# Causal mask of the second attention pass: a select by GpSimd on the exponentials instead of mask products on TensorE

### Which function is being tuned?

```python
mask = jnp.triu(jnp.ones((T, T), dtype=bool), k=1)
std_attn = softmax(jnp.where(mask, -inf, q @ k.T * scale))      # per head
std_out = std_attn @ v
geo_attn = softmax(jnp.where(mask, -inf, read_lines @ J_write.T * inc_scale))
geo_out = geo_attn @ geo_v
combined = (1 - gate) * std_out + gate * geo_out
# Mamba, run beside it: h = exp(delta * A) * h + delta * B * x1 ; y = sum over 16 states of h * C
```

### Which lines change?

The mask matrix causalT and its products in the second pass are gone; the first pass keeps its mask. After the three exponentials of a group, GpSimd sets to zero those with a key after the query, with two selects over four 128x128 diagonal blocks each; TensorE's product with the values waits for them. The order of steps on every engine is written anew: GpSimd gets 64 steps t (8 per sequence), TensorE has 191 steps w where it had 203, and many of them stand ahead of the first sequence.

```diff
     "pool": """
-        xppppcppppccnppffpmpcuuuuuuuuuuuuuuuucnoplpplffpmcuuuuuuuuuuuuuuuucnolppplffpuuuuuuuuuuuuucmuucu
...
+        xppppcpppcpttttttttcnppffppcmuututuuutuututuuutuuttucunopplpffclmpuuuutuuttuutuuuttuutuuuutcnolpp
...
@@ gpsimd
+            def future(f):
+
+                for g in range(8):
+                    yield
+                    pool.wait_ge(p_exp, f * 24 + 3 * g + 3)
+                    for part in (probs[:, g % 3, 0:4 * T].rearrange("p (c k n) -> p c k n", k=2, n=P)[:, :, 0],
+                                 probs[:, g % 3, 4 * T:6 * T].rearrange("p (c n) -> p c n", n=P)):
+                        last = G.affine_select(out=part, in_=part, compare_op=ALU.is_ge, fill=0.0, base=0,
+                                               pattern=[[0, 4], [1, P]], channel_multiplier=-1)
+                    last.then_inc(p_causal, 1)
@@ tensor, weigh(g)
-                    pe.wait_ge(p_exp, f * 24 + 3 * g + 3)
+                    pe.wait_ge(p_causal, f * 8 + g + 1)
@@ tensor, second pass
                         for k in range(2):
                             h = hd[2 * i + k]
-                            mm(ps_s[:, n % 3, k * T:(k + 1) * T], stack[0:R, 2 + a, h, 0:P], stack[0:R, a, h, :],
-                               start=(k == 0), stop=False)
-                        last = mm(ps_s[:, n % 3, :].rearrange("p (h q n) -> p h q n", q=2, n=P)[:, :, 0], ident_bf[:],
-                                  causalT[:].unsqueeze(1).to_broadcast([P, 2, P]), start=False)
+                            last = mm(ps_s[:, n % 3, k * T:(k + 1) * T], stack[0:R, 2 + a, h, 0:P], stack[0:R, a, h, :],
+                                      start=(k == 0), stop=(k == 1))
                     else:
-                        mm(ps_s[:, n % 3, :], ident_bf[:], causalT[:].unsqueeze(1).to_broadcast([P, 4, P]), stop=False)
                         for c, h in enumerate(hd):
                             last = mm(ps_s[:, n % 3, c * P:(c + 1) * P], stack[0:R, 2 + a, h, P:T], stack[0:R, a, h, P:T],
-                                      start=False, stop=(c == 3))
+                                      start=(c == 0), stop=(c == 3))
```

More of the change, by code:

```diff
@@ L40 @@
     "sp": """
-        pppppppcccppccpppcccrrprcrcrrrrppprppplpcclcrrrrrccrrrrppplpccrrrrpccrcrrlrrpppplpcpppccrrrrrrcc
-        rrrpppllcccpprrrrrccrrrpprppllcccrrrcrcpprrprprrppllcccrrrrcrcrrrrllrrrlrrrrrrll
+        ppppppcccppccppppcccrrrrccrrrppprrppplcccrrrrlccrrrrppprpppplcccrrrrcpcrrrrrppppllcprpcrrrrcccrr
+        rrpppllpcpppccrrrcrrpcrrrrpppllpccclrrrrrccrrrrppppllcccrrrrrccrrrrllrrrrrrrrrll
     """,
     "pool": """
-        xppppcppppccnppffpmpcuuuuuuuuuuuuuuuucnoplpplffpmcuuuuuuuuuuuuuuuucnolppplffpuuuuuuuuuuuuucmuucu
@@ L46 @@
-        nolppffppmuuuuuuuuuuuuuuuucclnolppffpplmuuuuuuuuuuuuuuuccunolpplffpcpmuuuuuuuuuuuuuuuunolcffcuuu
-        uuuuuuuuuuuumunollfflmuuuuuuuuuuuuuuuuoll
+        xppppcpppcpttttttttcnppffppcmuututuuutuututuuutuuttucunopplpffclmpuuuutuuttuutuuttuutuuuutcnolpp
+        plffcmuuuuutututuutuuuptututuutnoclppffpmpluuuuututuutuutuutuutututcncolppffppuuuutuutuuttuutuut
+        uuttluccumnolppffplpuuuutuuttuutuutuuuututcutcmnollffuuuutuutututuutuutuutcuumtnolfflmuuuuuuuuuu
+        uuuuuuoll
     """,
@@ L49 @@
     "act": """
[L50 to L54, removed]
@@ L55 @@
-        csscnsffllfmmmmmmssssssssssssssssll
+        pppppppppppcppppxpxxppcccccccccccccccccccccccccccnpppffppppfpmmmpmmmccccssccccsscccsccccsscccsss
+        cccscsccccssssncppppfpflpplpfmmmmpmmsscccccsccccscccssccccccsscscsccccsssccsssnppppcplffpplpfmmm
+        mmmssccccccsscccsscccsscccpssccccccssccccsscssnppppflfplppcfpmmpmmmmsscccscccccsssccscccsssccccc
+        csccsscccsccssppnpppplffplcfmpmmpmmmssccccscccssccsccccccsscscsccccscscccssccssnpppfpflpplpfpmmm
+        pmmmscccsccccsccssccsccccssccsscscccscssccccssnlfflfcmmmmmmsscccccscccsscccscccccssscccsssccccss
@@ L56 @@
+        cccssnffllfmmmmmmssssssssssssssssll
     """,
     "dve": """
[L58 to L62, removed]
@@ L63 @@
-        ccccmmcssssssssssssssNssssssssnsssnonfoccfofffccllccfffffcclccfccfmcccccccmccccmccmcssssssssssss
-        sssssssNsnsssnsnsfffoffoolfllffffffmllmmmsssssssssssssssssssssssssooollll
+        ppxxxxxxppcccccccccxcccxccccccccccccccNnnccnfffffccccpfffffcccpcfccfcccmcccccmcccccmcmssssssssss
+        ssssNssssssnssnsssnfffoffoccocccccplcplffffflccccxfcfcmccccclmccccccmmcsssssssssssssssssNsssnsss
+        ssnnoffofffoccccclpclpfffffcclccfccfmcccccccmcccccmmccssssssssssssNssssssssnssnsssnfffoffcolcocl
@@ L65 @@
+        cclfffffpplfccfccmcccccccmccccccmcccmcsssssssssssssssssssNssnssssnccoonfolffffcclcccclpffffflpcc
+        fccfmcccccccmccccccmmcsssssssssssssssssNsssnssnsssnffofffolccccocflcclffffpccplfccfcmcccclcccmcc
+        ccccmmcsssssssssssssssssssNsssnsssnonfoccofcfffclcclfffffcclccfccfmcccclcccmccccccmmcsssssssssss
+        sssssssNssnssnssnsffofffooflflfffffmllmmmsssssssssssssssssssssssssooollll
     """,
     "pe": """
-        ppppwwpppwppwwpxpppxccccccccccccxccccccwwcwpccccccccccccccccccccccccccccccccccccccNwcwwnncpnpccc
@@ L68 @@
[L68 to L77, removed]
+        wwwwwwwwwppwppppwwwwwwwwpwwpwwpppwwwwwwxwwppwwxwccwwcccccwccccpcwccccwcwccxwccccccwcccccccccwccc
@@ new lines @@
+        wccccccwwccccNcccccccccccwnpwnwncwcccwppfwfccwffwwcwwwppwcpfcccfcwwwwwwcccpmccmmcmccmccmmccccccw
+        ccwcccccccccccccccccsccccssccNcccccsnspsnnppsspspocfcpfccclccfclflcclpwllfccfccwcmccmmwcmcmccmmc
+        ccwcccwwccccccccccccccscccccccccsccccNccssccsnsnnspspsccopppflcccflclpcffclpllfccfcccccmwmccmmcc
+        mcmccwmccwcwccwccccccccccsccccscccNcccsccccccscccccsnnnssssppcpopcfpflcclcflfllplffccccpcmccmmcc
+        mccmccmmccccwccwwccccccccccccccswwccccsccscccccNccccccsccscsnppnsnccssopppplcclfccfcclffclwllcff
@@ L78 @@
+        ccpwcccwwmmccmmccmccmmccccccwwcccccccccccswccccccccscccscccwccNcccscsnsnnppcsssppocffcccfflplcwc
+        pllwwccwwlflfcwccpwwwcmccmccmmccmccmmccwccccwwcccccccccccccscccwcscccccccssNccccccscsnsnnsscowwc
+        clwcwwwcflflcfflccwwwwwlwwlfccfccwcccwwmmccmmccmccmmccccwcccwwwcccccwwccccccscccwccccsccccNcsccc
+        cccscnsnnssssowfwfwfflwlwwwwllwwwwwlffwwwwwwlmmmmwmwwmmwwwwwwsswwwwwwwwswwwwwwwswwswswwswswsowww
+        wwwwwlwwlllwwllwww
     """,
@@ L122, in build @@
         causal = sb("causal", [P, P], BF16)
-        causalT = sb("causalT", [P, P], BF16)
         cst = sb("cst", [P, 5])
@@ L286, in build @@
         m_r = [sem("m_qk_r"), sem("m_lines_r")]
-        st_ps, p_exp, pv_ps = (sem(n) for n in ("st_ps", "p_exp", "pv_ps"))
+        st_ps, p_exp, p_causal, pv_ps = (sem(n) for n in ("st_ps", "p_exp", "p_causal", "pv_ps"))
         att_sb, attT_ps = sem("att_sb"), sem("attT_ps")
@@ L455, in _ @@
             G = nc.gpsimd
-            for t_, v in ((ident, 0.0), (causal, 0.0), (causalT, 0.0), (xT, 0.0), (linesn, 0.0)):
+            for t_, v in ((ident, 0.0), (causal, 0.0), (xT, 0.0), (linesn, 0.0)):
                 last = G.memset(t_[:], v)
@@ L463, in _ @@
             G.affine_select(out=causal[:], in_=causal[:], compare_op=ALU.is_ge, fill=-BIG, base=0,
-                            pattern=[[-1, P]], channel_multiplier=1)
-            G.affine_select(out=causalT[:], in_=causalT[:], compare_op=ALU.is_ge, fill=-BIG, base=0,
-                            pattern=[[1, P]], channel_multiplier=-1).then_inc(s_pool0, 1)
+                            pattern=[[-1, P]], channel_multiplier=1).then_inc(s_pool0, 1)
             G.memset(dupw[:], 0.0)
@@ L587, in products @@
                                         bcrow[:, j % RING, 0], ALU.mult).then_inc(bx_sb, 1)
-            run("pool", x=(setup, (0,)), p=prep, c=core, m=mamba, n=norm, f=ffn, u=products, o=mamba_out, l=lora_ffn)
+            run("pool", x=(setup, (0,)), p=prep, c=core, t=future, m=mamba, n=norm, f=ffn, u=products, o=mamba_out, l=lora_ffn)
         @block.scalar
```

### What does the profiler show before the change?

How to read it: one execution, slowest core, us unless ns; L and a number is a source line. 1 busy time by engine, 2 the same in 40 slices (tenths; PEclk the granted TensorE clock), 3 DMA queues, 4 the chain that set the end, 5 groups by cost and what they waited for, 6 DMA issues and landing times.

```text
span 794.7 us, 12170 instructions
## 1 busy us (share of the span) xinstructions
PE 689.8 (87%) x4422; PEld 415.3 (52%) x4422; DVE 612.7 (77%) x1083; ACT 410.1 (52%) x832; POOL 387.3 (49%) x475
## 2 busy tenths in 40 slices
PE   5558968999999899998999899999897999869677
PEld 2225536556654665555546565466454665446224
DVE  1268177999879897998798778998799579973692
ACT  1213533964478447834685348735682439533542
POOL 6532123774368534933495337834573017612571
PEclk6677999999999999999999899999899699988899
DMA  5331300560144103411443004510452005000410
GB/s 138 67 120 50 115 13 9 163 195 25 29 136 143 59 33 117 153 68 61 128 134 136 1 22 137 192 41 2 126 174 90 0 11 181 34 8 1 153 66 8
DMA packets 41241, 66.40 MB, mean 84 GB/s; under 512 B 8041, under 2 KB 30398, under 8 KB 38846
## 3 DMA queue, kind: packets, MB, share of 16 engines
q1 hardware_dynamic: 39006, 64.58, 25.2%
q10 hardware_dynamic: 2176, 1.05, 0.5%
HBM read 57.68 MB, written 7.86 MB: 82 GB/s over the span
## 4 chain that ended last, share of the span: by engine, by line
PE 46%; DVE 30%; issue 12%; ACT 6%; POOL 4%; DMA 1%; SPq 1%; DVEq 0%; ACTq 0%; POOLq 0%
PE ps_s L1005 11%; PE ps_f L1005 11%; PE ps_y L1005 10%; DVE shared L963 10%; PE ps_n L1005 7%; PE ps_v L1005 4%; DVE mx L865 4%; POOL shared L586 3%; ACT probs L670 2%; PE ps_f L1009 1%; DVE bn L783 1%; ACT ps_f L733 1%; DVE x L794 1%; DVE rec L888 1%; DVE shared L972 1%
## 5 line engine op out<-in xcount | busy, mean ns | idle before, releaser
L586 POOL TENSOR_TENSOR shared<-u,bcrow 128x512 f32<-128x512 f32 x128 | 200.1, 1593 | 64.1 <-DMA bcrow<-bc_dram 52.0
L963 DVE TENSOR_TENSOR_SCAN shared<-ps_f,shared 128x512 f32<-128x512 f32 x128 | 151.0, 1207 | 12.0 <-ACT ps_f L733 6.5
L865 DVE TENSOR_REDUCE mx<-ps_s 128x2 f32<-128x512 f32 (+1 forms) x192 | 125.7, 685 | 40.5 <-PE ps_s L1005 38.9
L1005 PE MATMUL ps_s<-stack_mem 72*128 72x128 bf16 (+3 forms) x1024 | 142.7, 257 | 6.9 <-DVE mx L865 5.5
L1005 PE MATMUL ps_y<-shared,ident 128*128 128x512 f32 (+1 forms) x288 | 124.9, 564 | 11.3 <-DVE shared L972 10.5
L733 ACT ACTIVATE ps_f<-delta,amat 128x255 f32<-128x255 f32 x256 | 109.8, 473 | 32.5 <-DVE shared L963 31.7
L1005 PEld LDWEIGHTS ps_s<-stack_mem 74*128 74x128 bf16 (+1 forms) x1024 | 83.3, 102 | 62.5 <-issue 17.6
L1005 PE MATMUL ps_y<-zero_bf 128*128 128x512 bf16 x419 | 112.8, 398 | 1.1 <-DVE zero_bf L806 1.1
L670 ACT ACTIVATE probs<-ps_s 128x512 f32<-128x512 f32 x192 | 103.5, 594 | 19.2 <-PE ps_s L1005 18.8
L972 DVE TENSOR_TENSOR shared<-shared,bcrow 128x1024 f32<-128x1024 f32 x56 | 82.3, 1470 | 1.6
L1005 PEld LDWEIGHTS ps_y<-shared,ident 128*128 128x128 f32 x288 | 51.3, 194 | 52.5 <-issue 32.4
(11 more groups left out here) (213 smaller groups left out, 1061.2 us busy)
## 6 DMA issues: line engine op xcount, KB each, us to landing
bcrow<-bc_dram SPq DMA_DIRECT2D x64, 512.0 KB, 4.2
stack_mem<-stack_dram SPq DMA_DIRECT2D x96, 192.0 KB
stack_dram<-parts SPq DMA_DIRECT2D x24, 256.0 KB, 4.1
x_tm<-in_L_attn_x_dram ACTq DMA_DIRECT2D x8, 128.0 KB, 2.8
xb<-in_L_attn_x_dram SPq DMA_DIRECT2D x8, 128.0 KB, 2.2
out_dram<-y_out SPq DMA_DIRECT2D x8, 128.0 KB, 2.1
fmem<-in_L_attn_conv_w_dram SPq DMA_DIRECT2D x1, 512.0 KB
lmem<-in_L_ffn_W_dram SPq DMA_DIRECT2D x2, 256.0 KB
```

The costliest lines, as they stand in the source:

```text
L586: G.tensor_tensor(bx[:, j % 2, c], u[:, c].unsqueeze(1).to_broadcast([P, 2, T]), bcrow[:, j % RING, 0], ALU.mult).then_inc(bx_sb, 1)
L865: V.tensor_reduce(mx[:, a, min(i, 1), hd[0]:hd[-1] + 1:2], ps_s[:, n % 2].rearrange("p (h n) -> p h n", h=len(hd)), AX.X, ALU.max).then_in ...
L963: V.tensor_tensor_scan(hs[:, j % HB, c].rearrange("p n t -> p (n t)"), ps_f[:, c, :], bx[:, j % 2, c].rearrange("p n t -> p (n t)"), 0.0, ...
L1005: return nc.tensor.matmul(o, lhsT, rhs, start=start, stop=stop, **kw)
```

### How long did it take before?

| | before |
|---|---|
| time, median of 3 (us) | 803.4 (797.03 to 807.55) |
| profiled execution: time, span (us) | 796.39, 794.7 |
| TensorE busy | 689.8 us, 87% |
| TensorE weight loads | 415.3 us, 52% |
| VectorE busy | 612.7 us, 77% |
| ScalarE busy | 410.1 us, 52% |
| GpSimd busy | 387.3 us, 49% |
| chain of waits | PE 46%, DVE 30%, issue 12%, ACT 6%, POOL 4% |
| granted TensorE clock, mean | 0.931 |

### What happened to the run time?

The kernel now needs 16.1% more time.

The kernel after takes 920.88 us, the median of four runs (912.99 to 924.27), against 800.21 us in the runs of the kernel before beside it: a ratio of 1.161, 95% interval 1.155 to 1.167. That is 16% slower; 812 us were forecast, with 848 us as the upper end. The ratio sets fast runs against fast runs alone, so it is not the quotient of the two medians.

A forecast was written before the change was run, and what follows sets the result against it. GpSimd was to become the limit in the seven sequences with a scan alongside: 803 + 15 - 3 (first sequence's pass) = 815 us, leaned down to 812 us for the shorter TensorE queue; range 775 to 848 us.

The forecast's parts named there:

- The selects' own time: On GpSimd in the second pass, two selects of 128x512 per group: 0.65 us each, 1.3 us per group, 10.4 us per sequence.
- What that work costs in time: In the seven sequences with a scan alongside, GpSimd becomes the limit by about 2 us each: +15 us.
- The hand-over: On TensorE, products of values now wait for a select; the ring of three probability buffers mostly hides it; no size given.
- this pass give back 3 us: The first sequence's second pass, with no scan beside it, was to get some 3 us shorter.
- TensorE's relief: Mask products removed from TensorE shorten its path by 3.4 us per sequence; VectorE's 3.67 us per pair leaves little to gain.
- the case for a gain: Selects near 0.5 us keep GpSimd under VectorE's pace; TensorE saves 3.4 us per sequence: 776 us; over 2% faster: 0.27.

### Why was the prediction wrong?

The main cause: in the kernel after, TensorE's product of a group of four heads with its values waits for a select in GpSimd's in-order queue, which stands there among the products for the scan, and there is no slack for that wait; the seven stretches in which a scan runs beside a second attention pass took 239 us in all and take 350 us. With every select kept and six of eight such products issued one group later, the kernel went from 920.9 to 871.1 us.

*The selects' own time* was estimated at 0.65 us each and 10.4 us per sequence. They took 0.61 us undisturbed (a pair in 1.22 us), 0.74 us on the mean of all 128 (95.3 us), and added 9.2 us to GpSimd's busy time per stretch (27.5 to 36.7 us). This step held, with the mean a seventh above the estimate: beside a multiply of VectorE a pair took up to 2.21 us. The Trainium skill, "GPSIMD Engine Reference", section 4.1, calls elementwise work with one input on this engine roughly line-rate and work with two inputs about half as fast as on VectorE. This trace agrees: 0.61 us for a select of 512 elements, 1.26 us for a product of two inputs of that size, and 1.23 us for VectorE's multiply of twice the size.

*What that work costs in time* was put at 2 us per stretch, because the products for the scan ended well ahead of the last scan. With selects of the same size run on scratch tiles, which TensorE did not wait for, and no mask, a stretch grew from 33.9 to 38.8 us, 4.8 us, with GpSimd busy for 97% of it; the kernel took 836.3 us, against 800.7 us with no mask and no selects. The mechanism, GpSimd taking over as the limit, was right, the size low by more than half. Part of the difference is that GpSimd and VectorE hold each other up: in the kernel after, a product that takes 1.26 us alone took 2.24 us beside a multiply of VectorE, and a multiply that takes 1.23 us alone took 2.33 us beside a product. The Trainium skill, "SBUF — State Buffer", section "Terms", says that the two engines share a pair of ports, which one of them holds for its full instruction while the other is fully blocked. These rows agree: either instruction is longer by about 1 us, most of one instruction of the other engine.

*The hand-over* was dismissed in one clause: "the ring of three probability buffers mostly hides" the new wait. This is the step that failed. It put the wait at nothing, and gave no row for it. The ring lets ScalarE write ahead, but in TensorE's program order the product of a group with its values stands ahead of scores that ScalarE needs next. So exponential, select, product, scores and exponential form a circle, and the select's time is added to it. The plainest place is the first sequence's second pass, which has no scan beside it, so that GpSimd has hardly anything but selects there. In the kernel before, a group came every 2.09 us there (start us, us, instruction, and after it the wait, if any):

```profile
84.07 0.86 PE L1005 MATMUL ps_v<-probs,vz 128*32 128x256 f32 x16
...
85.51 1.57 ACT L670 ACTIVATE probs<-ps_s 128x512 f32<-128x512 f32 x3
...
86.16 0.86 PE L1005 MATMUL ps_v<-probs,vz 128*32 128x256 f32 x16
```

TensorE waited for nothing, but with nothing to spare: the first of the exponentials, on which the product at 86.16 rests, took 0.6 us and ended at about 86.11. In the kernel after, a group comes every 3.16 us (ps_v are products with the values, ps_s scores):

```profile
91.23 0.86 PE L1014 MATMUL ps_v<-probs,vz 128*32 128x256 f32 x16 [1.17 <-POOL probs L511]
...
92.02 0.83 PE L1014 MATMUL ps_s<-stack_mem 74*128 74x128 bf16 x8
92.45 1.57 ACT L679 ACTIVATE probs<-ps_s 128x512 f32<-128x512 f32 x3 [1.64 <-PE ps_s L1014]
93.12 1.22 POOL L511 TENSOR_SCALAR_AFFINE_SELECT probs<-probs 128x512 f32<-128x512 f32 x2 [1.94 <-ACT probs L679]
...
94.39 0.86 PE L1014 MATMUL ps_v<-probs,vz 128*32 128x256 f32 x16 [1.54 <-POOL probs L511]
```

and with no mask every 1.88 us:

```profile
84.09 0.86 PE L1007 MATMUL ps_v<-probs,vz 128*32 128x256 f32 x16 [0.25 <-ACT probs L672]
84.88 0.83 PE L1007 MATMUL ps_s<-stack_mem 74*128 74x128 bf16 x8
85.97 0.86 PE L1007 MATMUL ps_v<-probs,vz 128*32 128x256 f32 x16 [0.25 <-ACT probs L672]
```

The difference, 1.28 us, is the pair of selects of 1.22 us and a hop: none of it is hidden. Even without selects TensorE waited 0.25 us per group here. The first scan starts at 155.8 us, and at 140.4 us without a mask. The forecast had this pass give back 3 us; taking the mask products off and putting nothing in their place did bring the first scan forward by 2.9 us (143.3 to 140.4 us, both in the new order); with the selects it came 8.7 us later than before.

Beside a scan it is worse, since the queue is shared. With the selects replaced by a write of one column, so that only the hand-over was left, the kernel took 836.9 us with GpSimd no busier than before. The select waits behind products of 1.26 to 2.25 us each; while it waits for exponentials the products for the scan wait behind it; exponentials that are late hold up the decay factors behind them in ScalarE's queue, and with them the scan. The selects alone cost 4.9% over the kernel before, the hand-over alone 4.8%, both together 16.1%. In the first sequence the select's 1.2 us going round the circle in addition is seen in the rows. Beside a scan the rest was not taken apart: the granted clock was also lowest there, 0.77 on the mean of the stretches with both, against 0.88 with the selects alone and 0.86 with the hand-over alone, and a part of the rest may be its. Giving six of eight products with the values a group more of slack, with all selects kept, took the kernel from 920.9 to 871.1 us, and TensorE's products waited 60.9 us for selects instead of 106.0.

*TensorE's relief* was put at 3.4 us per sequence, of which little was to be had; the case for a gain, 776 us, counted all of it eight times. With no mask at all and nothing in its place the kernel took 800.7 us, and 799.0 us with the mask products in the same order: nothing was to be had. Though the chain of waits ran along TensorE, VectorE was busy for 95% of these stretches. So in this order even selects that cost no time would not have made the kernel faster.

*The new order* was not priced in the forecast. With it alone the kernel took 799.0 us, ratio 1.003.

*The clock*: in the stretches the rows show 0.73 to 0.86 granted where there was 0.94 to 1.00, after waits of up to 6 us; four products of the scan's sum took 3.39 us there and 1.88 us at full clock, and the weight loads of successive ones started 0.86 us apart instead of 0.43, which is the lower of the two levels, 1.2 GHz. TensorE's busy time for the same instructions rose from 209.0 us (no mask) to 247.5 us in the seven stretches, so its slower pace is some 38 us of busy time, where the stretches are 113 us longer. How much of the 38 lay on the path was not separated: more zero products ahead of the waits hardly raised the clock (0.77 to 0.87) and gave 913.3 us. The gain from issuing the products later may hold a little of it too, as the clock rose to 0.77 to 0.87 there.

### What carries over to other kernels?

Before moving work to an idle-looking engine, look past its duration to the place of the hand-over: draw the circle of who waits for whom in the stage, and ask how many steps of slack each in-order queue leaves; a ring of buffers is slack only if the consumer's queue does not put the consumption ahead of what the producer needs next. Here the slack could be read in the trace of the kernel before: exponentials ended about 0.05 us ahead of the product that needed them, with a pair of selects of 1.2 us to be put between. Price the removal too: with a second engine busy for 95% of the stage, taking work off the one on the chain of waits brought nothing here. If the hand-over must stay, issue the consumer a step later first; here that gave back 50 of 120 us.

### What did the runs show of the hardware that was not expected?

A select on GpSimd over 128x512 f32 took 0.61 us and one over 128x128 0.29 us; a pair of the former took 2.21 us instead of 1.22 where it began beside a VectorE multiply of two inputs in SBUF. A product on GpSimd (two inputs, 128x512) took 1.26 us alone and 2.24 us beside a VectorE multiply of two inputs in SBUF, and with GpSimd loaded by selects as well that multiply rose from 1.47 to 1.81 us on the mean. In stretches in which TensorE stood idle for about 30% of the time, in waits of up to 6.2 us, the granted clock was 0.73 to 0.86 on the mean where it had been 0.94 to 1.00, with single instructions at the pace of 1.2 GHz instead of 2.4: weight loads 0.86 us apart that had been 0.43.
